# Cross-attention block on eight cores: the inverse softmax sum moves to another PSUM bank, and two of four query projections run in three fp32r passes

## The chip, the cores and the metric

The kernel runs on the 8 NeuronCores of one Trainium2 chip. Each core computes one batch element by itself, with no exchange between the cores. The metric is the device time in microseconds of the slowest core.

## The reference

All arithmetic is fp32. Per batch element x is 256 x 512, the context is 256 x 512, there are 16 heads of 32:

```
x1 = layer_norm(x, ln1_w, ln1_b)
q = x1 @ q_w + q_b;  k = ctx @ k_w + k_b;  v = ctx @ v_w + v_b
attn = softmax(where(mask, q k^T / sqrt(32), min))
hidden = (attn @ v) @ cproj_w + cproj_b + x
y = gelu(layer_norm(hidden, ln2_w, ln2_b) @ fc_w + fc_b)      # 512 -> 2048
out = hidden + y @ proj_w + proj_b                            # 2048 -> 512
```

## The kernel before

Everything is written out by hand in one program per engine, with semaphores between them; there is no planner. SyncE issues every transfer in one fixed order: context, wk, x, wk, wq(0), the four blocks of wv, wq(1), a bias row, wq(2), wq(3), wc, two bias rows, then 32 weight tiles of 256 KB for the two big matrices (STREAM), the last 13 of them into places that earlier weights leave.

**Precision.** A product is made in one of two ways. Plain fp32 operands go to `matmul` as they are. Or both operands are split into a high part (ScalarE copies to fp32r) and a low part (raw minus high, on VectorE or GpSimd), and `three_passes` makes three matmuls in fp32r: high by high, high by low, low by high. Before the change K and Q (`project_k`, `project_q`, L661 and L676) are plain; V, the scores and the big matrices are in three passes. `project_q(g)` makes the transposed queries of four heads (128 rows) for all 256 tokens, in four matmuls of 256 columns; its result sits in PSUM bank 4, 5, 6 or 7 for g = 0 to 3, and is then split by `q_high` (ScalarE) and `q_low` (VectorE).

**Attention.** It runs in 8 units: a unit u is one half of the tokens (128) and one group of four heads. For each unit:
- TensorE, `scores(u)` (L712): 12 small matmuls into banks 0 to 3, a head to each bank.
- VectorE, `scores_out(u)` (L480): masks, scales, and takes the maximum of each head. It first needs the transposes of unit u-2 (`probs` has two buffers).
- ScalarE, `exps(u)` (L338): four exponentials with their sums.
- VectorE, `invert_sums(u)` (L492, L494): reciprocals, spread over 128 columns.
- TensorE, `transpose_probs(u)` (L736) into banks 4 and 5; ScalarE and VectorE copy one bank each (`copy_probs_t`, L345 and L487).
- TensorE, `spread_inverse(u)` (L722): transposes the spread reciprocals into columns 256 to 383 of bank INV_BANK = 0, which is also the bank of the first head's scores. ScalarE copies it out (`copy_inverse`, L352).
- TensorE, `probs_values(u)` (L753) into bank 6; VectorE multiplies by the inverse (`scale_attention`, L500).
- TensorE, `project_c` (L767): the output projection of a group, in plain fp32.

Since the inverse shares bank 0 with scores, `scores(u)` waits until the inverse of unit u-2 has been copied out, and `spread_inverse(u)` waits until VectorE has taken the first head's scores of unit u+1.

**Order ahead of and in attention.** TensorE: K, transposes of x, Q0, part of V(0), scores(0), V(0), Q1, the rest of V(0), scores(1), transpose_probs(0), spread_inverse(0), V(1), Q2, Q3; then for u = 1 to 6: scores(u+1), project_c of unit u-2, probs_values(u-1), spread_inverse(u), transpose_probs(u). ScalarE: q_high(0), exps(0), q_high(1), exps(1), copy_probs_t(0), copy_inverse(0), q_high(2), q_high(3), then for each u exps(u+1), copy_inverse(u), copy_probs_t(u). VectorE: q_low(0), scores_out(0), invert_sums(0), q_low(1), copy_values(0), scores_out(1), copy_probs_t(0), copy_values(1), q_low(2), q_low(3), invert_sums(1), then for each u scores_out(u+1), scale_attention(u-1), invert_sums(u+1), copy_probs_t(u). GpSimd: the four low parts of wv, two additions of a bias to the residual (L304, needed much later), then low parts of tiles (L295).

After attention come the two big products, split into pieces by columns, with TensorE at work throughout.

Of the kernel before, what the change touches and what calls it, by code (L numbers as in the profile page):

```python
# [59 lines left out]
        STREAM.append(("proj", _i - PROJ_LAG))  # L60
READY = 2 * EARLY

OWN = 19


def build(nc, x, ctx_t, mask, cols_in, rows_in, wq, wk, wv, wc, fc, proj, out):
    es = ExitStack()
    with es:
# [16 lines left out]
        normed = sb("normed", [P, QT, D], fp32)  # L85
        xy_at = at(KT * LQ * 4)
        x_aff, y_aff = sb("x_aff", [P, KT, LQ], fp32, xy_at), sb("y_aff", [P, KT, LQ], fp32, xy_at)
        y_hi, y_lo = [sb(n, [P, KT, LQ], fp32r) for n in ("y_hi", "y_lo")]
        ctx_sb = sb("ctx_sb", [P, KT, LK], fp32)
        ctx_hi, ctx_lo = [sb(n, [P, KT, LK], fp32r) for n in ("ctx_hi", "ctx_lo")]  # L90
        q_hi, q_lo, k_hi, k_lo = [sb(n, [P, G, LQ], fp32r) for n in ("q_hi", "q_lo", "k_hi", "k_lo")]
# [36 lines left out]

        w_at = [at(4 * TILE) for _ in range(3)]
        wk_sb, wq_sb = [sb(n, [P, G, KT, P], fp32, o) for n, o in zip(("wk_sb", "wq_sb"), w_at)]  # L130
        w_at.append(at(4 * TILE))
        wv_sb, wv_lo = [sb(n, [P, KT, D], t, w_at[2]) for n, t in (("wv_sb", fp32), ("wv_lo", fp32r))]
        wv_hi = sb("wv_hi", [P, KT, D], fp32r, w_at[3])
        wc_sb = sb("wc_sb", [P, KT, D], fp32)
# [1 line left out]
        for here in w_at:  # L136
# [17 lines left out]
        LAST_BANK = (6, 7)  # L154
        ACC = 4
        PV_BANK = 6
        INV_BANK = 0
        K_BANK = (4, 5, 6, 7)
        Q_BANK = (4, 5, 6, 7)
        V_BANK = 7  # L160
# [3 lines left out]
        Y_BANKS = ((2, 3), (7, 6))  # L164

        names = """cols_loaded mask_loaded v_row_loaded rows_loaded out_stored wc_loaded
            ctx_split_hi ctx_split_lo wv_split_hi wv_split_lo ident_zero ident_ready spark_ready consts mask_line_made mask_mm mask_ready
            tile_split_hi tile_low_dve tile_low_pool
            ln1_stats ln1_mv ln1_var ln1_rstd x_normed x_tr x_aff_act x_aff_dve
            k_mm q_mm v_mm k_split_hi k_split_lo q_split_hi q_split_lo v_copied  # L170
# [103 lines left out]
        @block.gpsimd  # L274
        def _(pool):
            pool.memset(spark[:, :], 1.0).then_inc(s["spark_ready"], 1)
            pool.memset(ident[:, :], 0.0).then_inc(s["ident_zero"], 1)
            pool.wait_ge(s["ident_zero"], 1)
            pool.affine_select(out=ident[:, :], in_=ident[:, :], compare_op=ALU.not_equal, fill=1.0,
                               base=0, pattern=[[-1, P]], channel_multiplier=1).then_inc(s["ident_ready"], 1)  # L280
            pool.memset(mhalf[:, :], -0.5).then_inc(s["consts"], 1)

            pool.wait_ge(s["consts"], 1)
            for t in range(QT):
                pool.wait_ge(s["ln1_var"], t + 1)
                pool.tensor_tensor(rstd[:, t:t + 1], var_eps[:, t:t + 1], mhalf[:, 0:1], ALU.pow).then_inc(s["ln1_rstd"], 1)

            for k in range(KT):
                pool.wait_ge(s["wv_split_hi"], k + 1)
                pool.tensor_tensor(wv_lo[:, k], wv_sb[:, k], wv_hi[:, k].bitcast(fp32), ALU.subtract).then_inc(s["wv_split_lo"], 1)  # L290

            def tile_low(j):
                hi, lo, raw = tiles[j]
                pool.wait_ge(s["tile_split_hi"], j - EARLY + 1)
                pool.tensor_tensor(lo[:], raw[:], hi[:].bitcast(fp32), ALU.subtract).then_inc(s["tile_low_pool"], 1)  # L295

            def ln2_rstd(t):
                pool.wait_ge(s["ln2_var"], t + 1)
                pool.tensor_tensor(rstd[:, t:t + 1], var_eps[:, t:t + 1], mhalf[:, 0:1], ALU.pow).then_inc(s["ln2_rstd"], 1)

            pool.wait_ge(s["rows_loaded"], 16)
            pool.wait_ge(s["x_normed"], QT)
            for t in range(QT):
                pool.tensor_tensor(res[:, t, :], res[:, t, :], c_bias, ALU.add).then_inc(s["cb_added"], 1)  # L304
            tile_low(EARLY)
            tile_low(EARLY + 1)

            def add_proj_bias(t):

                pool.wait_ge(s["y_normed"], QT)  # L310
                pool.tensor_tensor(res[:, t, :], res[:, t, :], p_bias, ALU.add).then_inc(s["pb_added"], 1)

            ln2_rstd(0)
            tile_low(READY - 1)
            ln2_rstd(1)
            for j in range(READY, len(STREAM)):
                if not low_on_dve(j):
                    tile_low(j)
                if j == READY + 3:
                    add_proj_bias(0)  # L320
                if j == READY + 7:
                    add_proj_bias(1)

        @block.scalar
        def _(act):
# [23 lines left out]
            def copy_inverse(u):  # L349
                act.wait_ge(s["inv_tr"], u + 1)  # L350
                need(act, "att_made", u - 1)
                act.activation(inv_t[:, u % 2, :], psum[:, INV_BANK, LK:LK + P], ACT.Copy).then_inc(s["inv_copied"], 1)  # L352

            def affine_y(t):

# [38 lines left out]
            def wv_high(k):  # L394
                act.wait_ge(wv_loaded[k], 16)
                act.activation(wv_hi[:, k], wv_sb[:, k], ACT.Copy).then_inc(s["wv_split_hi"], 1)

            ctx_high(0)
            ctx_high(1)
            act.wait_ge(s["cols_loaded"], 16)  # L400
# [12 lines left out]
            wv_high(3)  # L413
            q_high(0)
            exps(0, range(GH))
            q_high(1)
            exps(1, range(GH))
            copy_probs_t(0, 0)
            copy_inverse(0)
            q_high(2)  # L420
            q_high(3)
            for u in range(1, UNITS - 1):
                exps(u + 1, range(GH))
                copy_inverse(u)
                copy_probs_t(u, 0)
                if 2 <= u < 4:
                    tile_high(EARLY + u - 2)
            copy_probs_t(UNITS - 1, 0)
# [21 lines left out]
        def _(dve):  # L450
# [135 lines left out]
            invert_sums(0)  # L586
            q_low(1)
            copy_values(0)
            scores_out(1)
            copy_probs_t(0)  # L590
            copy_values(1)
# [49 lines left out]
        def _(pe):  # L641
# [23 lines left out]
            def project_q(g):  # L665

                if g < 3:
                    pe.wait_ge(s["k_split_lo"], g + 1)
                else:
                    pe.wait_ge(s["v_copied"], KC)  # L670
                out_q = psum[:, Q_BANK[g], 0:LQ]
                pe.wait_ge(wq_loaded[g], 16)
                pe.wait_ge(s["x_aff_act"], 1)
                pe.wait_ge(s["x_aff_dve"], 1)
                for k in range(KT):
                    ins = nc.tensor.matmul(out_q, wq_sb[:, g, k, :], x_aff[:, k, :], start=(k == 0), stop=(k == KT - 1))  # L676
                ins.then_inc(s["q_mm"], 1)

            def project_v(t, ks=range(KT)):
                cut = slice(t * P, (t + 1) * P)  # L680
# [14 lines left out]
            def scores(u):  # L695

                t, g = unit(u)
                pe.wait_ge(s["q_split_hi"], g + 1)
                pe.wait_ge(s["k_split_lo"], g + 1)
                if u == 0:  # L700
                    pe.wait_ge(s["x_aff_act"], 1)
                    pe.wait_ge(s["x_aff_dve"], 1)
                    pe.wait_ge(s["mask_ready"], 1)
                need(pe, "scores_taken", u * GH)
                need(pe, "inv_copied", u - 1)
                passes = ((q_hi, k_hi), (q_hi, k_lo), (q_lo, k_hi))
                for n, (a, b) in enumerate(passes):
                    if a is q_lo:
                        pe.wait_ge(s["q_split_lo"], g + 1)
                    for hh in range(GH):  # L710
                        part = slice(hh * HD, (hh + 1) * HD)
                        ins = nc.tensor.matmul(psum[:, hh, 0:LK], a[part, g, t * P:(t + 1) * P], b[part, g, :],  # L712
                                               start=(n == 0), stop=(n == len(passes) - 1))
                        if n == len(passes) - 1:
                            ins.then_inc(s["scores_mm"], 1)

            def spread_inverse(u):

                pe.wait_ge(s["inv_spread"], u + 1)
                need(pe, "inv_copied", u)  # L720
                pe.wait_ge(s["scores_taken"], min((u + 1) * GH + 1, UNITS * GH))
                nc.tensor.transpose(psum[:, INV_BANK, LK:LK + P], inv_wide[:, u % 2].rearrange("p h d -> p (h d)"),  # L722
                                    ident[:, :]).then_inc(s["inv_tr"], 1)

            def transpose_probs(u, pairs=range(2)):
# [14 lines left out]
            def probs_values(u):  # L740

                t, g = unit(u)
                if u == 0:
                    pe.wait_ge(s["v_copied"], KC)
                    pe.wait_ge(s["q_split_lo"], G - 1)

                need(pe, "att_made", u)
                pe.wait_ge(s["probs_t_act"], u + 1)
                pe.wait_ge(s["probs_t_dve"], u + 1)
                for c in range(KC):  # L750
                    for hh in range(GH):
                        dims = slice(hh * HD, (hh + 1) * HD)
                        ins = nc.tensor.matmul(psum[dims, PV_BANK, 0:P], values[:, c, (g * GH + hh) * HD:(g * GH + hh + 1) * HD],  # L753
                                               probs_t[:, u % 2, hh, c, :], start=(c == 0), stop=(c == KC - 1))
                ins.then_inc(s["pv_mm"], 1)
# [111 lines left out]
            for u in range(1, UNITS - 1):  # L867
                scores(u + 1)
                if u >= 2:
                    project_c((u - 2) // G, [(u - 2) % G])  # L870
                probs_values(u - 1)
                spread_inverse(u)
                transpose_probs(u)
            project_c(1, [1])
            transpose_probs(UNITS - 1)
            spread_inverse(UNITS - 1)
# [73 lines left out]
```

## Time and profile before

| what | us |
|---|---|
| median of 2 runs | 111.32 (110.90 and 111.74) |
| the profiled execution, device time | 111.42 |
| its slowest core (core 7), span from first to last instruction | 109.6 |
| the other seven cores, span | 107.9 to 108.8 |
| TensorE busy on core 7 | 102.3 (93%) |
| ScalarE, VectorE, GpSimd busy | 65.0, 60.9, 37.2 |

The span of the slowest core and 1.8 us around it make the device time. The profile below is of core 7.

### The profile page before, as it was taken

Reading aid. Unit: us, or ns where it says so; the run is one execution under the profiler, and the core shown is the slowest. Engines: PE = TensorE matmul, PEld = TensorE weight load, DVE = VectorE, ACT = ScalarE, POOL = GpSimd, SP = SyncE. Lnnn points to the kernel's source line nnn. Section 1 sums busy time; section 2 is a strip of 40 time slices with the busy share of each in tenths; the row PEclk is TensorE's granted clock in tenths of the full one; section 3 lists DMA queues with packets and bytes.
Section 4 is the critical chain, followed back from the end, with each engine's and each line's share of the span. In section 5 each row is a group of like instructions: output and inputs, shape, how many; then the busy total and the mean of one; then the engine's idle time right before and its main releaser. Section 6 shows DMA issues by size and latency. Waiting matters only on the chain.

```text
span 109.6 us, 2227 instructions; the slowest of 8 cores (107.9 to 109.6 us)
## 1 busy us (share of the span) xinstructions
PE 102.3 (93%) x783; PEld 82.9 (76%) x783; DVE 60.9 (56%) x178; ACT 65.0 (59%) x175; POOL 37.2 (34%) x36
## 2 busy tenths in 40 slices
PE   6996999999985999999999999999999999999990
PEld 6984976878854385556565989999999999999880
DVE  0225863575256746979983787898556333211161
ACT  5220486729119578867939789998666666322200
POOL 3001349400800004400010606999996444400000
PEclk9999999999999599999999999999999999999999
DMA  1999999999999999610000003840000000000005
GB/s 61 213 198 328 333 297 237 291 358 371 321 280 310 302 306 324 228 59 0 0 6 0 0 3 90 257 134 4 0 0 0 0 9 0 0 0 0 0 0 191
DMA packets 7932, 15.10 MB, mean 138 GB/s; under 512 B 1010, under 2 KB 1266, under 8 KB 7794
## 3 DMA queue, kind: packets, MB, share of 16 engines
q1 hardware_dynamic: 7922, 14.97, 44.4%
q8 instruction: 6, 0.10, 0.4%
q14 instruction: 4, 0.03, 0.1%
HBM read 14.44 MB, written 0.52 MB: 137 GB/s over the span
## 4 chain that ended last, share of the span: by engine, by line
PE 77%; DMA 7%; ACT 7%; DVE 2%; SPq 2%; issue 2%; ACTq 0%
DMA wk_sb<-wk 7%; PE psum L676 6%; PE psum L816 6%; PE psum L817 6%; PE psum L767 6%; PE psum L818 6%; PE psum L647 6%; PE psum L646 6%; PE psum L645 6%; ACT probs L338 6%; PE psum L798 5%; PE psum L712 5%; PE psum L736 4%; PE psum L661 3%; PE psum L753 3%; PE psum L689 2%
## 5 line engine op out<-in xcount | busy, mean ns | idle before, releaser
L295 POOL TENSOR_TENSOR w_proj_lo<-w_proj_raw,w_proj_hi 128x512 fp32r<-128x512 f32 x15 | 21.6, 1453 | 24.7 <-ACT w_proj_hi L372 24.7
L338 ACT ACTIVATE probs<-probs,negmax 128x256 f32<-128x256 f32 x32 | 15.9, 497 | 8.0 <-DVE negmax L480 8.0
L521 DVE TENSOR_TENSOR h_lo<-psum,h_hi 128x256 fp32r<-128x256 f32 (+1 forms) x19 | 7.3, 382 | 17.3 <-ACT psum L382 16.9
L381 ACT ACTIVATE h_hi<-psum,cols 128x256 fp32r<-128x256 f32 (+1 forms) x19 | 8.4, 443 | 13.3 <-PE psum L647 12.6
L647 PE MATMUL psum<-y_hi,w_fc_lo 128*128 128x256 f32 x52 | 14.7, 283 | 0.0
L646 PE MATMUL psum<-y_lo,w_fc_hi 128*128 128x256 f32 x52 | 14.7, 283 | 0.0
L645 PE MATMUL psum<-y_hi,w_fc_hi 128*128 128x256 f32 x52 | 14.6, 282 | 0.0
L528 DVE TENSOR_TENSOR w_fc_lo<-w_fc_raw,w_fc_hi 128x512 fp32r<-128x512 f32 x12 | 11.8, 981 | 1.8 <-ACT w_fc_hi L372 0.8
L480 DVE CUSTOM_DVE_ANT_0 probs<-psum,mask_row 128x256 f32<-128x256 f32 x32 | 11.7, 420 | 0.9 <-PE psum L712 0.9
L816 PE MATMUL psum<-w_proj_hi,h_hi 128*128 128x512 f32 x30 | 12.1, 403 | 0.0
L817 PE MATMUL psum<-w_proj_lo,h_hi 128*128 128x512 f32 x30 | 11.8, 395 | 0.0
L818 PE MATMUL psum<-w_proj_hi,h_lo 128*128 128x512 f32 x30 | 11.7, 389 | 0.0
L645 PEld LDWEIGHTS psum<-y_hi,w_fc_hi 128*128 128x128 f32 x52 | 9.9, 191 | 0.6
L646 PEld LDWEIGHTS psum<-y_lo,w_fc_hi 128*128 128x128 f32 x52 | 9.9, 191 | 0.5
L372 ACT ACTIVATE w_proj_hi<-w_proj_raw 128x512 fp32r<-128x512 f32 x16 | 10.0, 634 | 0.0
L647 PEld LDWEIGHTS psum<-y_hi,w_fc_lo 128*128 128x128 f32 x52 | 9.9, 191 | 0.0
L767 PE MATMUL psum<-wc_sb,att 128*128 128x512 f32 x16 | 9.6, 694 | 0.0
L661 PE MATMUL psum<-ctx_sb,wk_sb 128*128 128x256 f32 x32 | 7.8, 387 | 1.0 <-DMA wk_sb<-wk 1.0
L736 PE MATMUL psum<-ident,probs 128*128 128x128 f32 x64 | 8.6, 274 | 0.0
L372 ACT ACTIVATE w_fc_hi<-w_fc_raw 128x512 fp32r<-128x512 f32 x13 | 8.2, 639 | 0.0
L382 ACT ACTIVATE psum<-psum,cols 128x256 f32<-128x256 f32 (+1 forms) x19 | 7.8, 413 | 0.0
L736 PEld LDWEIGHTS psum<-ident,probs 128*128 128x128 f32 x64 | 7.1, 141 | 1.0 <-issue 0.9
(91 smaller groups left out, 190.4 us busy)
## 6 DMA issues: line engine op xcount, KB each, us to landing
w_fc_raw<-fc SPq DMA_DIRECT2D x16, 256.0 KB, 12.3
w_proj_raw<-proj SPq DMA_DIRECT2D x16, 256.0 KB, 12.4
wk_sb<-wk SPq DMA_DIRECT2D x4, 256.0 KB, 6.2
wq_sb<-wq SPq DMA_DIRECT2D x4, 256.0 KB, 9.3
wv_sb<-wv SPq DMA_DIRECT2D x4, 256.0 KB, 7.1
wc_sb<-wc SPq DMA_DIRECT2D x1, 1024.0 KB, 14.2
ctx_sb<-ctx_t SPq DMA_DIRECT2D x2, 256.0 KB, 4.2
res<-x SPq DMA_DIRECT2D x2, 256.0 KB, 6.9
```

Of the source, the lines that this page charges most:

```text
L295: pool.tensor_tensor(lo[:], raw[:], hi[:].bitcast(fp32), ALU.subtract).then_inc(s["tile_low_pool"], 1)
L338: act.activation(probs[:, u % 2, hh, :], probs[:, u % 2, hh, :], ACT.Exp, bias=negmax[:, u % 2, hh:hh + 1], scale=-1.0, accum_out=sums[:, ...
L372: act.activation(hi[:], raw[:], ACT.Copy).then_inc(s["tile_split_hi"], 1)
L528: dve.tensor_tensor(lo[:], raw[:], hi[:].bitcast(fp32), ALU.subtract).then_inc(s["tile_low_dve"], 1)
L645: nc.tensor.matmul(bank, a_hi, b_hi, start=(n == 0), stop=False)
L646: nc.tensor.matmul(bank, a_hi, b_lo, start=False, stop=False)
L647: ins = nc.tensor.matmul(bank, a_lo, b_hi, start=False, stop=(n == len(parts) - 1))
L736: ins = nc.tensor.transpose(psum[:, PT_BANKS[pair], col:col + P], probs[:, u % 2, 2 * pair + n, c * P:(c + 1) * P], ident[:, :])
L767: ins = nc.tensor.matmul(psum[:, C_BANK, :], att[:, t, g], wc_sb[:, g], start=(g == 0), stop=(g == G - 1))
L816: nc.tensor.matmul(acc, h_hi[:, i % 4, tokens], hi[:, :], start=(i == 0), stop=False)
L817: nc.tensor.matmul(acc, h_hi[:, i % 4, tokens], lo[:, :], start=False, stop=False)
L818: ins = nc.tensor.matmul(acc, h_lo[:, i % 4, tokens], hi[:, :], start=False, stop=end)
```

## The change

- The inverse of units 0 to 6 goes to bank 6 (PV_BANK, columns 256 to 383); only unit 7's stays in bank 0. The waits follow: scores no longer wait for `copy_inverse`; `spread_inverse(u)` waits for scale_attention(u-1) and no longer for the scores of the next unit; `probs_values(u)` waits until the inverse of its own unit has been copied; and Q2, whose result is in bank 6 too, waits for copy_inverse(0).
- In the loop TensorE makes transpose_probs(u) ahead of spread_inverse(u), and ScalarE copy_probs_t ahead of copy_inverse.
- Q2 and Q3 run in three fp32r passes. The normed and scaled input x_aff is split by two ScalarE copies (`x_high`, 128x512 each) and two VectorE subtractions (128x512 each); wq(2) and wq(3) are split by one ScalarE copy and one GpSimd subtraction each.
- The new instructions' places: ScalarE exps(0), **x_high(0)**, q_high(1), **x_high(1)**, **wq_high(2)**, exps(1), copy_probs_t(0), copy_inverse(0), **wq_high(3)**, q_high(2). VectorE copy_values(0), **x_lo(0)**, **x_lo(1)**, scores_out(1). GpSimd: after wv's low parts, **wq_lo(2)**, **wq_lo(3)**, then the bias additions.
- 17 tiles of the stream have a place of their own, not 19, so that tiles 19 and 20 wait until Q3 is made; before, tiles 21 and 22 did.

```diff
-OWN = 19
+OWN = 17
...
+        wq_lo = sb("wq_lo", [P, G, KT, P], fp32r, w_at[1])
+        wq_hi = sb("wq_hi", [P, G, KT, P], fp32r, w_at[4])
...
-        INV_BANK = 0
+        INV_BANK = [PV_BANK] * (UNITS - 1) + [0]
...
+            for g in (2, 3):
+                pool.wait_ge(s["wq_split_hi"], g - 1)
+                pool.tensor_tensor(wq_lo[:, g], wq_sb[:, g], wq_hi[:, g].bitcast(fp32), ALU.subtract).then_inc(s["wq_split_lo"], 1)
...
             q_high(0)
             exps(0, range(GH))
+            x_high(0)
             q_high(1)
+            x_high(1)
+            wq_high(2)
             exps(1, range(GH))
             copy_probs_t(0, 0)
             copy_inverse(0)
+            wq_high(3)
             q_high(2)
             q_high(3)
             for u in range(1, UNITS - 1):
                 exps(u + 1, range(GH))
+                copy_probs_t(u, 0)
                 copy_inverse(u)
-                copy_probs_t(u, 0)
...
             copy_values(0)
+            for n in range(2):
+                half = slice(2 * n, 2 * n + 2)
+                dve.wait_ge(s["x_split_hi"], n + 1)
+                dve.tensor_tensor(x_lo[:, half, :], x_aff[:, half, :], x_hi[:, half, :].bitcast(fp32),
+                                  ALU.subtract).then_inc(s["x_split_lo"], 1)
             scores_out(1)
...
+                if Q_BANK[g] == PV_BANK:
+                    pe.wait_ge(s["inv_copied"], 1)
...
+                pe.wait_ge(s["x_split_lo"], 2)
+                pe.wait_ge(s["wq_split_lo"], g - 1)
+                three_passes(out_q, [(wq_hi[:, g, k, :], wq_lo[:, g, k, :], x_hi[:, k, :], x_lo[:, k, :])
+                                     for k in range(KT)]).then_inc(s["q_mm"], 1)
...
                 need(pe, "scores_taken", u * GH)
-                need(pe, "inv_copied", u - 1)
...
-                need(pe, "inv_copied", u)
-                pe.wait_ge(s["scores_taken"], min((u + 1) * GH + 1, UNITS * GH))
+                if u < UNITS - 1:
+                    need(pe, "att_made", u)
+                else:
+                    pe.wait_ge(s["scores_taken"], UNITS * GH)
...
                 need(pe, "att_made", u)
+                pe.wait_ge(s["inv_copied"], min(u + 1, UNITS - 1))
...
                 probs_values(u - 1)
+                transpose_probs(u)
                 spread_inverse(u)
-                transpose_probs(u)
```

## Rows read from the trace of the kernel before

**Rows 1.** Spans and granted TensorE clock by core, fastest, next slowest and slowest.

```profile
core 5: 108.8 us, clock 1.000
core 6: 107.9 us, clock 1.000
core 7: 109.6 us, clock 0.984
```

**Rows 2.** The page's chain that ended last, by engine.

```profile
PE 77%; DMA 7%; ACT 7%; DVE 2%; SPq 2%; issue 2%; ACTq 0%
```

**Rows 3.** TensorE's timeline: start, us, operation, [idle before <- releaser].

```profile
27.68 3.61 PE L676 MATMUL psum<-x_aff,wq_sb 128*128 128x256 f32 x16
...
35.43 0.57 PE L712 MATMUL psum<-k_hi,q_hi 32*128 32x256 f32 x4 [1.08 <-ACT inv_t L352]
```

**Rows 4.** Waits between engines, 15 to 75 us: total, times, longest.

```profile
PE psum L712 <- ACT inv_t L352: 1.7, 4, 1.1
```

**Rows 5.** VectorE's timeline in attention, units 6 and 7.

```profile
47.58 0.68 DVE L487 COPY probs_t<-psum 128x512 f32<-128x512 f32 x1
...
48.23 0.42 DVE L480 CUSTOM_DVE_ANT_0 probs<-psum,mask_row 128x256 f32<-128x256 f32 x1
...
51.81 0.43 DVE L480 CUSTOM_DVE_ANT_0 probs<-psum,mask_row 128x256 f32<-128x256 f32 x1
```

**Rows 6.** Stretches of core 7: length, busy time of each engine, granted clock, DMA.

```profile
34.00:36.00 2.00, 0.92 (x13) 0.71 (x13) 1.06 (x6) 1.76 (x8) 0.00 (x0) 0.87 1.06 309
36.00:38.00 2.00, 2.00 (x11) 0.63 (x6) 1.66 (x9) 1.04 (x5) 0.00 (x0) 0.50 0.97 298
```

**Rows 7.** The first of these stretches on core 0.

```profile
34.00:36.00 2.00, 0.92 (x17) 0.65 (x14) 1.06 (x6) 1.86 (x8) 0.00 (x0) 1.00 1.06 313
```

**Rows 8.** TensorE's timeline in the first big product, three passes apart.

```profile
68.60 0.28 PE L645 MATMUL psum<-y_hi,w_fc_hi 128*128 128x256 f32 x1
...
68.95 0.28 PE L645 MATMUL psum<-y_hi,w_fc_hi 128*128 128x256 f32 x1
```

**Rows 9.** Splitting instructions of 128x512 by line: ns min/median/max, first and last start.

```profile
L396 ACT ACTIVATE wv_hi<-wv_sb x4: 619/620/626, 14.6 to 17.0; 128x512 fp32r<-128x512 f32 x4
L290 POOL TENSOR_TENSOR wv_lo<-wv_sb,wv_hi x4: 1267/1284/1292, 15.3 to 19.2; 128x512 fp32r<-128x512 f32 x4
L561 DVE TENSOR_TENSOR ctx_lo<-ctx_sb,ctx_hi x2: 691/692/694, 4.6 to 7.6; 128x512 fp32r<-128x512 f32 x2
L528 DVE TENSOR_TENSOR w_fc_lo<-w_fc_raw,w_fc_hi x12: 682/1052/1335, 66.0 to 90.0; 128x512 fp32r<-128x512 f32 x12
```

**Rows 10.** ScalarE's timeline from 22 to 32 us.

```profile
22.50 0.48 ACT L332 ACTIVATE q_hi<-psum,cols 128x256 fp32r<-128x256 f32 x1 [0.65 <-PE psum L676]
24.47 0.51 ACT L338 ACTIVATE probs<-probs,negmax 128x256 f32<-128x256 f32 x1 [1.49 <-DVE negmax L480]
...
26.45 0.57 ACT L345 ACTIVATE probs_t<-psum 128x512 f32<-128x512 f32 x1
26.93 0.26 ACT L352 ACTIVATE inv_t<-psum 128x128 f32<-128x128 f32 x1
29.61 0.47 ACT L332 ACTIVATE q_hi<-psum,cols 128x256 fp32r<-128x256 f32 x1 [2.42 <-PE psum L676]
31.34 0.47 ACT L332 ACTIVATE q_hi<-psum,cols 128x256 fp32r<-128x256 f32 x1 [1.25 <-PE psum L676]
```

**Rows 11.** SyncE's issue of wq(2) and wq(3), and the landing of wq's four transfers.

```profile
10.08 1.26 SPq L229 DMA_DIRECT2D wq_sb<-wq x2
...
DMA to landing us min/median/max: 7.2/9.3/10.4
```

**Rows 12.** VectorE's timeline from 23 to 33 us.

```profile
23.41 0.68 DVE L556 TENSOR_TENSOR values<-psum,rows 128x512 f32<-128x512 f32 x1
24.01 0.42 DVE L480 CUSTOM_DVE_ANT_0 probs<-psum,mask_row 128x256 f32<-128x256 f32 x1
...
32.59 0.42 DVE L480 CUSTOM_DVE_ANT_0 probs<-psum,mask_row 128x256 f32<-128x256 f32 x1
```

**Rows 13.** Timelines of VectorE and GpSimd, both splitting from SBUF at once.

```profile
81.52 1.33 DVE L528 TENSOR_TENSOR w_fc_lo<-w_fc_raw,w_fc_hi 128x512 fp32r<-128x512 f32 x1
...
76.37 7.64 POOL L295 TENSOR_TENSOR w_proj_lo<-w_proj_raw,w_proj_hi 128x512 fp32r<-128x512 f32 x5
```

More of the change, by code:

```diff
@@ L87, in build @@
         x_aff, y_aff = sb("x_aff", [P, KT, LQ], fp32, xy_at), sb("y_aff", [P, KT, LQ], fp32, xy_at)
-        y_hi, y_lo = [sb(n, [P, KT, LQ], fp32r) for n in ("y_hi", "y_lo")]
+        xy = [at(KT * LQ * 4) for _ in range(2)]
+        x_hi, x_lo = [sb(n, [P, KT, LQ], fp32r, o) for n, o in zip(("x_hi", "x_lo"), xy)]
+        y_hi, y_lo = [sb(n, [P, KT, LQ], fp32r, o) for n, o in zip(("y_hi", "y_lo"), xy)]
         ctx_sb = sb("ctx_sb", [P, KT, LK], fp32)
@@ L130, in build @@
         wk_sb, wq_sb = [sb(n, [P, G, KT, P], fp32, o) for n, o in zip(("wk_sb", "wq_sb"), w_at)]
-        w_at.append(at(4 * TILE))
+        w_at += [at(4 * TILE) for _ in range(2)]
+        wq_lo = sb("wq_lo", [P, G, KT, P], fp32r, w_at[1])
+        wq_hi = sb("wq_hi", [P, G, KT, P], fp32r, w_at[4])
         wv_sb, wv_lo = [sb(n, [P, KT, D], t, w_at[2]) for n, t in (("wv_sb", fp32), ("wv_lo", fp32r))]
@@ L166, in build @@
         names = """cols_loaded mask_loaded v_row_loaded rows_loaded out_stored wc_loaded
-            ctx_split_hi ctx_split_lo wv_split_hi wv_split_lo ident_zero ident_ready spark_ready consts mask_line_made mask_mm mask_ready
+            ctx_split_hi ctx_split_lo wv_split_hi wv_split_lo wq_split_hi wq_split_lo x_split_hi x_split_lo ident_zero ident_ready spark_ready consts mask_line_made mask_mm mask_ready
             tile_split_hi tile_low_dve tile_low_pool
@@ L351, in copy_inverse @@
                 need(act, "att_made", u - 1)
-                act.activation(inv_t[:, u % 2, :], psum[:, INV_BANK, LK:LK + P], ACT.Copy).then_inc(s["inv_copied"], 1)
+                act.activation(inv_t[:, u % 2, :], psum[:, INV_BANK[u], LK:LK + P], ACT.Copy).then_inc(s["inv_copied"], 1)
             def affine_y(t):
@@ L396, in wv_high, with wq_high, x_high @@
                 act.activation(wv_hi[:, k], wv_sb[:, k], ACT.Copy).then_inc(s["wv_split_hi"], 1)
+            def wq_high(g):
+                act.wait_ge(wq_loaded[g], 16)
+                act.activation(wq_hi[:, g], wq_sb[:, g], ACT.Copy).then_inc(s["wq_split_hi"], 1)
+            def x_high(n):
+                act.wait_ge(s["x_aff_dve"], 1)
+                act.activation(x_hi[:, 2 * n:2 * n + 2, :], x_aff[:, 2 * n:2 * n + 2, :], ACT.Copy).then_inc(s["x_split_hi"], 1)
             ctx_high(0)
@@ L670, in project_q @@
                     pe.wait_ge(s["v_copied"], KC)
+                if Q_BANK[g] == PV_BANK:
+                    pe.wait_ge(s["inv_copied"], 1)
                 out_q = psum[:, Q_BANK[g], 0:LQ]
[L672 to L677, printed above, removed]
+                if g < 2:
+                    pe.wait_ge(wq_loaded[g], 16)
+                    pe.wait_ge(s["x_aff_act"], 1)
+                    pe.wait_ge(s["x_aff_dve"], 1)
+                    for k in range(KT):
+                        ins = nc.tensor.matmul(out_q, wq_sb[:, g, k, :], x_aff[:, k, :], start=(k == 0), stop=(k == KT - 1))
+                    ins.then_inc(s["q_mm"], 1)
+                    return
+                pe.wait_ge(s["x_split_lo"], 2)
+                pe.wait_ge(s["wq_split_lo"], g - 1)
+                three_passes(out_q, [(wq_hi[:, g, k, :], wq_lo[:, g, k, :], x_hi[:, k, :], x_lo[:, k, :])
+                                     for k in range(KT)]).then_inc(s["q_mm"], 1)
             def project_v(t, ks=range(KT)):
@@ L719, in spread_inverse @@
                 pe.wait_ge(s["inv_spread"], u + 1)
-                need(pe, "inv_copied", u)
-                pe.wait_ge(s["scores_taken"], min((u + 1) * GH + 1, UNITS * GH))
-                nc.tensor.transpose(psum[:, INV_BANK, LK:LK + P], inv_wide[:, u % 2].rearrange("p h d -> p (h d)"),
+                if u < UNITS - 1:
+                    need(pe, "att_made", u)
+                else:
+                    pe.wait_ge(s["scores_taken"], UNITS * GH)
+                nc.tensor.transpose(psum[:, INV_BANK[u], LK:LK + P], inv_wide[:, u % 2].rearrange("p h d -> p (h d)"),
                                     ident[:, :]).then_inc(s["inv_tr"], 1)
```

## The prediction

> **What bounds the kernel now.** First the cores [rows 1]: the profiled one, core 7, is 0.8 us longer than the next slowest and the only one with a mean clock under 1. Its device time of 111.42 us is the span of 109.6 and 1.8 around it, and lies 0.1 above the median of the runs shown (111.32), so the sum below is made against 111.42. Then the chain that ended last [rows 2]: 77% of the span is TensorE. Outside attention, TensorE is the bound: what ends Q3 later moves everything behind it by as much, unless attention takes it up.
>
> Then TensorE around the change [rows 3]: Q2 and Q3 start at 27.68 without an idle time and take 3.61 us; after them comes attention, where scores(3) waits 1.08 us for the copy of the inverse. Four such waits together are 1.7 us [rows 4]. They look like the thing to win. But VectorE says otherwise [rows 5]: copy_probs_t ends at 48.26 and scores_out starts at 48.23, back to back, and the next scores_out of a unit starts at 51.81, 3.58 later. This is a loop through two engines that TensorE isn't in: scores_out(u), exps(u) on ScalarE, invert_sums(u) and copy_probs_t(u-1) on VectorE behind it in its order, then scores_out(u+1). The change leaves this loop as it is.
>
> Last the clock [rows 6]: on core 7 the granted clock falls between 34 and 36 us, a stretch in which TensorE worked 0.92 of 2 us, and from 36 to 38 it is 0.50 throughout, 1.2 GHz. Core 0 worked the same 0.92 us and kept 2.4 GHz [rows 7]. So a sparse stretch there brings a fall on one core of eight, and 0.8 us on the slowest span.
>
> **The passes.** In plain fp32 the 16 records of Q2 and Q3 are 8 matmuls, 3.61 us in all, the last ending at 31.29. In fp32r one k takes three passes in 68.95 - 68.60 = 0.35 us [rows 8], so each projection is 12 x 0.117 = 1.40, and the last pass ends 0.28 after its start. Had all operands been ready at 27.68, Q3 would end at 27.68 + 23 x 0.117 + 0.28 = 30.65: **0.64 saved**.
>
> **ScalarE's four copies.** One of 128x512 costs 0.62 [rows 9]. x_high(0) falls into the idle 0.65 ahead of q_high(1); x_high(1) and wq_high(2), 1.24 together, into the 1.49 ahead of exps(1) [rows 10]. wq(2) and wq(3) are issued by 11.34 and land at most 10.4 later [rows 11], so by 21.8, before the copy at 23.5. These three cost nothing; without that cover each would cost up to 0.62 on the next exps. wq_high(3) stands behind copy_inverse(0), ahead of q_high(2), in an idle 2.42: its price is below.
>
> **VectorE's two subtractions, the step that decides.** They stand ahead of scores_out(1), which today starts at 24.01 back to back with copy_values(0) [rows 12]. There is no gap here: VectorE's idle time comes only after scores_out(1) and copy_probs_t(0). Alone one takes 0.69 [rows 9], two 1.35 with the small overlap of starts. But GpSimd's wq_lo(2) starts at about 24.15 (x_high(1) 22.9 to 23.5, wq_high(2) to 24.07), and when both engines split from SBUF the subtraction takes 1.05 in the median and 1.33 at most, and five of GpSimd's take 7.64, 1.53 each for 1.28 alone [rows 9, 13]. The first is mostly alone (0.7), the second with GpSimd (1.1): **scores_out(1) 1.8 later**; ends 1.35 and 2.66 (two at 1.33).
>
> The Trainium skill, SBUF — State Buffer, in the section "Who interferes with whom", calls the pair of ports that VectorE and GpSimd share an exclusive lock, held for the whole instruction, while the loser fully blocks. The trace's 1.33 is 0.64 above the 0.69 alone, less than a whole 1.28 of GpSimd. By a lock held throughout, the second subtraction would start after GpSimd's, as in the last rival below.
>
> **The new wait.** Q2 now waits for copy_inverse(0). Today scores_out(1) at 24.01 leads to exps(1) at 24.47, copy_probs_t(0) at 26.45 and copy_inverse(0) from 26.93 to 27.19 [rows 10], ready for TensorE at about 27.3, with 0.4 to spare. Shifted by 1.8 it ends at 29.0, and Q2 starts at 29.1 instead of 27.68, a stall of 1.4. Behind it on TensorE are Q3, scores(2), probs_values(0) and transposes; ScalarE's q_high(2) and, by VectorE's order, q_low(3), invert_sums(1) and scores_out(2) wait for that.
>
> **Q3's weights.** wq_high(3) comes after copy_inverse(0): 0.55 more, 0.08 to GpSimd, 1.28 for wq_lo(3), 0.1 to TensorE. Q3 starts at 27.19 + 1.8 + 0.55 + 0.08 + 1.28 + 0.1 = 31.0, half a microsecond after Q2's last pass has started (30.5), and ends 11 x 0.117 + 0.28 = 1.56 later, at 32.56 against 31.29: **+1.3**. So the shift is the delay of scores_out(1) less 0.5, from +0.8 to +2.1 for its two ends. The 0.64 is inside this sum.
>
> **Attention.** scores_out(2) follows the end of Q3 at 1.3 now (32.59 after 31.29 [rows 10, 12]) through q_high(3), q_low(3) and invert_sums(1), none of them changed: it starts at 33.9. From there the loop of 3.58 runs on. Call that start T. TensorE today starts scores(3) at T + 2.84, VectorE can take them from T + 3.58. Without the wait, TensorE goes through transposes(1), then spread_inverse(1) waits for scale_attention(0) behind scores_out(2) (T + 1.7), and scores(3) starts near T + 2.0: earlier, and of no use, as VectorE is the later one. In later units scale_attention is done while TensorE is still in the transposes that now come first; the added wait of probs_values(u) for its own inverse is hidden by scores and project_c of the next unit (over 1 us). Bounds: 0 to -0.3, and that in unit 3 of core 7 alone, where the scores of 35.43 at the low clock (about 1.0 us, an estimate from the 0.57 of the first four matmuls [rows 3]) reach VectorE at 36.4, behind T + 3.58 = 36.2. I take **0**; the order of copy_probs_t and copy_inverse, 0 too, since the second pair of transposes waits for VectorE's copy. If VectorE's cover were gone, the 1.7 us of waits would be won, the first rival.
>
> **The rest, one answer.** GpSimd's bias additions move 4 us back; they are needed some 20 us later. Tile 19 is issued after Q3, about 1 us later than now, into a queue that is full (DMA share 0.97 to 1.06 [rows 6]); its first use is beyond 60 us. The bank of the inverse, the shared buffers x_hi and y_hi: nothing. What comes after attention shifts whole.
>
> **Sum**: 111.42 + 1.3 = **112.7 us**, 1.2% above the median.
>
> **Rivals.** (a) *The gains are real*: the subtractions find a gap after all, Q3 ends 0.64 earlier and the waits for the inverse are won: 111.42 - 0.64 - 1.7 = 109.1. For it speak the 1.08 and 1.7 [rows 3, 4]; against it the order on VectorE and the loop [rows 5, 12]. Chance 0.05. (b) *The same shift, but the clock no longer falls*, since TensorE no longer waits for the inverse behind 34 us; the 0.8 by which core 7 stands out goes: 111.9. Chance 0.18. (c) *Slower by over 2%*: between 27.8 and 31.0 TensorE works 1.4 of 3.2 us, as sparsely as before the fall on core 7. If the clock falls there as well, Q3 at 1.2 GHz takes 1.4 more on the path: 112.7 + 1.4 = 114.1. It decides from the point where the clock is 0.5 at 31 us on the core that is slowest. For it: core 7's fall; against: core 0's same load without one [rows 6, 7]. Chance 0.15. (d) *The ports are held for whole instructions*: wq_lo(2) gets in between, scores_out(1) comes 0.69 + 1.28 + 0.69 = 2.66 later, so +2.1: 113.5. Against: no subtraction of twelve took longer than 1.34 [rows 9]. Chance 0.10. The page named above is what this one rests on. (e) That the passes don't pay is no rival of its own: it is the forecast.
>
> **How the numbers follow.** Forecast 0.52. A measurement of this kernel tells about 2% from no change, 109.1 to 113.5. Faster: most of (a), 0.03. Slower: (c) and a part of (d) and of the forecast's upper end, 0.18. Within: 0.79. The range leaves out (a) and the last of (c) with (d): from 111.1 (shift 0.8 with clock gain, 111.4, less 0.3 in unit 3) to 114.4 (c with 0.3 more of contention).
>
> **What the profile after would show.** VectorE's x_lo at 24.0 and 24.7, the second over 1 us; scores_out(1) at 25.8; TensorE idle ahead of Q2 for over 1 us, released by ScalarE's inv_t, and ahead of Q3 for 0.5, released by GpSimd's wq_lo; the end of Q3 near 32.6; scores_out 3.58 apart from there to unit 7, with idle time of TensorE ahead of spread_inverse; the undisturbed cores 1.3 above their 107.9 to 108.8. The prediction is wrong if Q2 starts before 28.5, if the units are closer than 3.5 us, or if the clock behaves differently on the slowest core.

## The result, and the profile after

| | before | after |
|---|---|---|
| median | 111.13 us (12 runs) | 112.21 us (13 runs) |
| lowest | 110.65 | 111.85 |
| ratio | 1 | 1.0092, 95% interval 1.0070 to 1.0114 |
| the profiled execution, its slowest span | 111.42, 109.6 | 112.25, 110.4 |

The kernel became 0.9% slower, clear of the noise and within the 2% of "no change". The forecast was 112.7, range 111.1 to 114.4. A few executions that are far slower than the others of the same kernel, some of them with a whole die at a low clock, are left out of the ratios and of the counts of cores further down.

The median counts the slowest of eight cores, and a core whose clock fell is a different thing from one that was kept waiting, so the cores come first: the profiled one after the change is core 4 [rows 1 for before].

```profile
core 4: 110.4 us, clock 0.995
...
core 7: 109.5 us, clock 0.996
...
die 0 (median of its cores): 109.8 us, clock 1.000
```

The chain that ended last, by engine, answers to [rows 2]:

```profile
PE 76%; DMA 7%; issue 5%; POOL 3%; DVE 2%; SPq 2%; ACT 2%; DVEq 0%; POOLq 0%
```

GpSimd has come into it with 3%: wq_lo, ahead of Q3. In the profiled executions the undisturbed cores (those with a mean clock over 0.99) went from 108.5 in the median to about 110.0, 1.5 us more, while the slowest went from 109.6 to 110.4, 0.8 more. The difference between the two is that core 7 of before, with its stretch at half clock, has no counterpart after.

To lay executions and cores over each other I count from scores_out(0), the start of VectorE's first unit, which the change doesn't touch: 19.31 before on core 7, 19.55 after on core 4. VectorE, GpSimd and ScalarE of core 4 (start, us, operation, [idle before <- releaser]) answer to [rows 10, 12]:

```profile
24.25 2.38 DVE L611 TENSOR_TENSOR x_lo<-x_aff,x_hi 128x512 fp32r<-128x512 f32 x2
...
24.85 1.78 DVE L611 TENSOR_TENSOR x_lo<-x_aff,x_hi 128x512 fp32r<-128x512 f32 x1
...
26.55 0.41 DVE L499 CUSTOM_DVE_ANT_0 probs<-psum,mask_row 128x256 f32<-128x256 f32 x1
...
34.72 0.42 DVE L499 CUSTOM_DVE_ANT_0 probs<-psum,mask_row 128x256 f32<-128x256 f32 x1
...
24.33 1.75 POOL L297 TENSOR_TENSOR wq_lo<-wq_sb,wq_hi 128x512 fp32r<-128x512 f32 x1 [3.66 <-ACT wq_hi L407]
30.32 1.29 POOL L297 TENSOR_TENSOR wq_lo<-wq_sb,wq_hi 128x512 fp32r<-128x512 f32 x1 [4.24 <-ACT wq_hi L407]
...
29.47 0.26 ACT L359 ACTIVATE inv_t<-psum 128x128 f32<-128x128 f32 x1
29.63 0.62 ACT L407 ACTIVATE wq_hi<-wq_sb 128x512 fp32r<-128x512 f32 x1
...
33.47 0.48 ACT L339 ACTIVATE q_hi<-psum,cols 128x256 fp32r<-128x256 f32 x1 [1.46 <-PE psum L671]
```

The two x_lo take 2.38 us, the wq_lo beside them 1.75 where the same instruction later takes 1.29. They are not slowed evenly. The two told apart (ns min/median/max, first and last start):

```profile
L611 DVE TENSOR_TENSOR x_lo<-x_aff,x_hi x2: 682/1231/1780, 24.3 to 24.9; 128x512 fp32r<-128x512 f32 x2
```

The first takes 0.68, as it does alone, and ends at 24.93. GpSimd's wq_lo(2), begun at 24.33, ends at 26.08, which is 1.15 after that. The second x_lo, begun at 24.85, takes 1.78 and ends at 26.63, 0.55 after wq_lo(2). The two engines took turns.

scores_out(1) starts 7.00 after scores_out(0), where it was 4.70: 2.30 later. The inverse's copy ends at 29.73, and ScalarE's split of wq(3) stands right behind it. On TensorE both halves of the price are seen, against the unbroken 3.61 of [rows 3]. The last line of these is in the loop and is taken up further down.

```profile
27.68 0.39 PE L723 MATMUL psum<-wv_hi,ctx_lo 128*128 128x512 f32 x1
29.82 0.36 PE L669 MATMUL psum<-x_hi,wq_hi 128*128 128x256 f32 x1 [1.76 <-issue]
...
31.76 0.36 PE L669 MATMUL psum<-x_hi,wq_hi 128*128 128x256 f32 x1 [0.27 <-POOL wq_lo L297]
...
36.53 0.30 PE L755 MATMUL psum<-ident,inv_wide 128*128 128x128 f32 x1 [0.95 <-DVE att L519]
```

The 1.76 ahead of Q2 is put down to "issue"; the copy of the inverse that ended 0.09 earlier names the releaser. Q3 waits for GpSimd. Then scores_out(2) comes 15.17 after scores_out(0), against 13.28 before: **+1.89**.

VectorE's loop, which answers to [rows 5]:

```profile
48.22 0.68 DVE L506 COPY probs_t<-psum 128x512 f32<-128x512 f32 x1
...
48.82 0.41 DVE L499 CUSTOM_DVE_ANT_0 probs<-psum,mask_row 128x256 f32<-128x256 f32 x1
...
52.35 0.41 DVE L499 CUSTOM_DVE_ANT_0 probs<-psum,mask_row 128x256 f32<-128x256 f32 x1
```

From the start of probs_t's copy to scores_out it is 0.60 now and was 0.65 (47.58 to 48.23). Starts on this engine overlap the instruction ahead by 0.08; before, VectorE sat 0.05 per unit waiting for TensorE's scores, which in turn had waited for the copy of the inverse. TensorE of the kernel before, core 7, ahead of that same unit:

```profile
47.50 0.39 PE L712 MATMUL psum<-k_hi,q_hi 32*128 32x256 f32 x4 [0.19 <-ACT inv_t L352]
```

The units come every 3.52 or 3.53, on every core, not 3.58: five of them, **-0.28**. That leaves 1.6 of the 1.89; the 0.1 to the 1.5 of the undisturbed cores is a remainder that was not traced.

### The profile page after: what moved, and what is told of

It is laid out like the page before. It is cut to its first block, busy times and chain, and to the rows that moved or that the text cites. A ratio compares the mean times of both kernels' runs of the same rounds, so it can differ in the third digit from the quotient of the medians.

```text
span 110.4 us, 2250 instructions; the slowest of 8 cores (109.5 to 110.4 us)
## 1 busy us (share of the span) xinstructions
PE 102.6 (93%) x791; PEld 83.3 (75%) x791; DVE 62.2 (56%) x180; ACT 66.9 (61%) x179; POOL 40.2 (36%) x38
## 4 chain that ended last, share of the span: by engine, by line
PE 76%; DMA 7%; issue 5%; POOL 3%; DVE 2%; SPq 2%; ACT 2%; DVEq 0%; POOLq 0%
PE psum L801 7%; DMA wk_sb<-wk 7%; PE psum L669 7%; PE psum L671 7%; PE psum L670 6%; PE psum L850 6%; PE psum L851 6%; PE psum L852 6%; PE psum L769 6%; PE psum L832 5%; PE psum L787 4%; PE psum L685 3%; PE psum L703 3%; PE psum L743 3%; POOL wq_lo L297 3%
## 5 line engine op out<-in xcount | busy, mean ns | idle before, releaser
L801 PE MATMUL psum<-wc_sb,att 128*128 128x512 f32 x16 | 8.7, 635 | 0.0
L685 PE MATMUL psum<-ctx_sb,wk_sb 128*128 128x256 f32 x32 | 8.4, 408 | 0.3 <-DMA wk_sb<-wk 0.3
```

Source lines behind the costliest of these rows:

```text
L685: ins = nc.tensor.matmul(out_k, wk_sb[:, g, k, :], ctx_sb[:, k, :], start=(k == 0), stop=(k == KT - 1))
L801: ins = nc.tensor.matmul(psum[:, C_BANK, :], att[:, t, g], wc_sb[:, g], start=(g == 0), stop=(g == G - 1))
```

## The experiments

Every kernel was timed beside the kernel before, whose cores are counted here over both rounds of experiments together. "Unit 2" is the start of scores_out(2) after scores_out(0), on the profiled execution's undisturbed cores. It is 13.28 before and 15.17 after; the cores of one kernel agree within 0.05 where nothing else is said. "Low core": its mean clock over the run is under 0.99.

| kernel | x_lo pair | unit 2 | unit | ratio to before (95%) | low cores |
|---|---|---|---|---|---|
| before | - | 13.28 | 3.58 | 1 | 59 of 288 |
| after | 2.38 | 15.17 | 3.52 | 1.0092 (1.0070 to 1.0114) | 1 of 104 |
| x_lo later | 1.28 | 12.90 | 3.52 | 0.9865 (0.9813 to 0.9916) | 0 of 32 |
| no contention | 1.28 | 14.10 | 3.52 | 0.9974 (0.9943 to 1.0005) | 0 of 72 |
| bank alone | - | 13.30 | 3.52 | 0.9895 (0.9843 to 0.9947) | 0 of 32 |
| passes alone | 2.35 | 15.17 | 3.58 | 1.0207 (1.0143 to 1.0271) | 24 of 32 |
| wq(3) earlier | 2.38 | 14.69 | 3.52 | 1.0035 (1.0002 to 1.0068) | 2 of 72 |
| both earlier | 1.80, 2.88 | 13.15, 14.23 | 3.52 | 0.9995 (0.9967 to 1.0022) | 0 of 72 |
| q_low(3) later | 1.28 | 12.30 | 3.52 | 0.9818 (0.9772 to 0.9864) | 0 of 32 |
| passes well placed | 1.28 | 12.88 | 3.58 | 0.9949 (0.9910 to 0.9988) | 10 of 72 |

**The subtractions in VectorE's gap.**

```diff
             copy_values(0)
-            for n in range(2):
-                half = slice(2 * n, 2 * n + 2)
-                dve.wait_ge(s["x_split_hi"], n + 1)
...
             scores_out(1)
             copy_probs_t(0)
+            for n in range(2):
+                half = slice(2 * n, 2 * n + 2)
+                dve.wait_ge(s["x_split_hi"], n + 1)
...
             copy_values(1)
```

> The whole change, but VectorE's two subtractions x_lo stand behind copy_probs_t(0) instead of ahead of scores_out(1). Theory A (the loss is that they delay scores_out(1), and through it exps(1), copy_inverse(0), Q2, wq_high(3), Q3): scores_out(1) comes 4.7 us after scores_out(0) as before the change (7.0 with it), x_lo runs in VectorE's idle time and ends near 27.5, Q2 starts without a stall, Q3 waits 0.1 to 0.3 us for wq_lo(3); scores_out(2) is 12.7 to 12.9 us after scores_out(0), where before has 13.3 and the change 15.2; with the units at 3.52 the undisturbed cores are at 107.6 to 108.0 against 108.5 before, ratio 0.990 to 0.994. Theory B (the passes and splits cost by themselves, through ScalarE's and GpSimd's added work): scores_out(2) stays over 14.5 us after scores_out(0) and the ratio over 1.003.

Theory A holds in its steps. VectorE of core 4:

```profile
24.44 0.41 DVE L499 CUSTOM_DVE_ANT_0 probs<-psum,mask_row 128x256 f32<-128x256 f32 x1
...
25.81 0.69 DVE L506 COPY probs_t<-psum 128x512 f32<-128x512 f32 x1
26.42 1.28 DVE L613 TENSOR_TENSOR x_lo<-x_aff,x_hi 128x512 fp32r<-128x512 f32 x2
28.31 0.69 DVE L575 TENSOR_TENSOR values<-psum,rows 128x512 f32<-128x512 f32 x1 [0.61 <-PE psum L723]
```

scores_out(1) is back at its old distance (4.74), the pair takes 1.28 with GpSimd idle, and there is still 0.61 of idle time behind it. Q2 follows V(1) without a stall. Unit 2 at 12.90 is 2.27 earlier than with the change, and the median 110.15. So the passes do save; their place lost it. The ratio lies below what was expected, by about 0.5 us that the units' starts don't hold: this is the clock, below.

**No splitting at the same time.**

```diff
+            pool.wait_ge(s["x_split_lo"], 2)
             for g in (2, 3):
```

> The whole change, but GpSimd begins wq_lo(2) only when VectorE has made both x_lo, so that the two engines don't split at the same time. Theory A with contention: the pair of x_lo takes 1.35 us instead of 2.38, scores_out(1) comes 6.05 us after scores_out(0), not 7.0, scores_out(2) 14.2 after it, not 15.2; wq_lo(2) ends near 27, before Q2 needs it; ratio to the kernel before 1.000 to 1.003. Rival (the 2.38 has another cause, transfers into SBUF or ScalarE's copy of wq beside it): x_lo stays over 2 us and the ratio at 1.009.

The pair takes 1.28 instead of 2.38, scores_out(1) comes 5.92 after scores_out(0), and unit 2 falls from 15.17 to 14.10. GpSimd and VectorE splitting from SBUF at once cost 1.07 us. The position by itself costs 1.20 (14.10 against the 12.90 of the first experiment), and the passes give 0.38 back: 1.89 in all. The rival is out. The ratio, 0.9974, lies below the expected 1.000 to 1.003; here too no core is low.

**The bank alone.** All four Q in plain fp32, and x_high, x_lo, wq_high and wq_lo left out.

```diff
-                if g < 2:
+                if g < 4:
                     pe.wait_ge(wq_loaded[g], 16)
```

> Only the first half of the change: the inverse in bank 6 with its waits and orders; Q2 and Q3 in plain fp32, nothing split for them. Theory A: Q2 starts at its old time, scores_out(2) 13.3 us after scores_out(0) as before; the units come every 3.52 instead of 3.58, together 0.3 us; undisturbed cores at 108.2, ratio 0.995 to 0.999, with TensorE idle ahead of spread_inverse. Rival (the four waits for the inverse were worth their 1.7 us, and the change's other half hides the gain): units under 3.45, ratio 0.985 to 0.988.

Unit 2 and the unit length are as theory A had them, and part of the wait has only moved: TensorE of core 5 stands 0.95 ahead of the inverse's transpose, nearly as long as it stood ahead of scores(3) [rows 3].

```profile
34.65 0.30 PE L743 MATMUL psum<-ident,inv_wide 128*128 128x128 f32 x1 [0.95 <-DVE att L512]
```

The kernel before had two waits here, the 1.08 and, ahead of the same transpose, this one (core 7):

```profile
33.16 0.30 PE L722 MATMUL psum<-ident,inv_wide 128*128 128x128 f32 x1 [0.73 <-DVE negmax L480]
```

But the ratio, 0.9895, is below both the 0.995 to 0.999 of theory A and above the rival's 0.988: 1.15 us in the median for 0.3 in the units. Most of the rest stands in the last column of the table. In 36 runs of the kernel before, 59 of 288 cores are low, their spans 109.9 in the median against 108.8 for the others. In 29 of the 36 runs there is at least one, and in 28 of these it is the slowest core. The median is 111.85 for the 29 runs and 111.07 for the seven without a low core, so the low cores are worth about 0.6 in the median of all (111.65). In the four runs of the bank alone there is none. The last 0.25 is in neither, and was not traced.

**The passes alone.** The waits and orders around the inverse are those of the kernel before, and Q2 waits for no inverse.

```diff
-        INV_BANK = [PV_BANK] * (UNITS - 1) + [0]
+        INV_BANK = [0] * UNITS
...
-                if Q_BANK[g] == PV_BANK:
-                    pe.wait_ge(s["inv_copied"], 1)
...
+                need(pe, "inv_copied", u - 1)
```

> Only the second half of the change: Q2 and Q3 in three passes with all their splits where the change puts them; the inverse stays in bank 0 with the old waits and orders, so Q2 doesn't wait for copy_inverse(0). Theory A: Q2 starts at about 27.8 without a stall, but Q3 waits for wq_lo(3), since wq_high(3) still stands behind exps(1) and copy_inverse(0) on ScalarE: Q3 ends where the change has it, scores_out(2) is 15.1 to 15.2 after scores_out(0), the units at 3.58; ratio 1.012 to 1.015. Rival C (it is the added wait of Q2 for the inverse that costs): Q3 ends 1 us or more earlier than with the change, scores_out(2) is at most 14.2 after scores_out(0), ratio under 1.006.

One thing was overlooked in the expectation: with the inverse in bank 0, spread_inverse(0) waits for the first of scores_out(1), and it stands ahead of V(1). So the delay of scores_out(1) reaches TensorE even earlier. Core 5, the only one that kept its clock:

```profile
27.84 0.30 PE L752 MATMUL psum<-ident,inv_wide 128*128 128x128 f32 x1 [1.89 <-DVE negmax L499]
...
32.12 0.28 PE L671 MATMUL psum<-x_hi,wq_lo 128*128 128x256 f32 x1
32.49 0.36 PE L669 MATMUL psum<-x_hi,wq_hi 128*128 128x256 f32 x1
```

Q2 needs no inverse here, and yet Q3 starts 12.21 after scores_out(0), and unit 2 comes at 15.17, both where the change has them, since Q3 waits for wq_lo(3) (ended 32.35). So the loss doesn't need the added wait of Q2, and rival C's forecast is out. The experiment doesn't give Q2 an early start, though: with V(1) late, Q2 starts 10.53 after scores_out(0), where the change has 10.27. What Q2's own lateness costs is seen in the next experiment. On the other seven cores the clock fell behind the stall of 1.89; core 0's stretches (length, busy time of each engine, clock, DMA):

```profile
28.00:30.00 2.00, 2.00 (x7) 1.51 (x6) 0.21 (x1) 1.85 (x7) 0.07 (x1) 0.50 1.10 295
30.00:32.00 2.00, 2.00 (x11) 1.71 (x10) 0.60 (x1) 0.00 (x0) 2.00 (x2) 0.66 0.94 296
```

V(1) took 4.3 us instead of 2.8, and unit 2 came at 16.40. That is what makes the ratio 1.0207 where 1.012 to 1.015 was expected.

**The weights of Q3 split earlier.**

```diff
             wq_high(2)
+            wq_high(3)
             exps(1, range(GH))
             copy_probs_t(0, 0)
             copy_inverse(0)
-            wq_high(3)
```

> The whole change, but ScalarE's wq_high(3) stands ahead of exps(1), behind wq_high(2), where ScalarE idles for over 2 us. Theory A: Q2 starts as with the change, held by copy_inverse(0); Q3 follows it without the wait for wq_lo(3) (0.4 us less, Q3's first pass 1.4 after Q2's instead of 1.94); but wq_lo(3) now runs right behind wq_lo(2), beside the second x_lo, so the pair of x_lo may take up to 0.3 longer than 2.38; scores_out(2) 14.7 to 15.0 us after scores_out(0), where the change has 15.2; units 3.52. Rival (the order of wq_high(3) is of no account, Q3's lateness is all Q2's): 15.15 or more.

Unit 2 at 14.69, 0.48 earlier than the change: Q3 no longer waits. The term "Q3's weights" stands, and the late Q2 by itself still keeps unit 2 1.79 behind the 12.90 of the first experiment. The pair x_lo stayed at 2.38 exactly, not longer: the second x_lo had its turn before wq_lo(3) had one.

**Both earlier.** The two edits together.

> x_lo behind copy_probs_t(0) as in the first experiment, and wq_high(3) ahead of exps(1). If contention of VectorE and GpSimd is what stretches x_lo: wq_lo(3) now runs 1.3 to 2.6 us behind wq_lo(2)'s start, beside x_lo, whose pair takes 1.7 to 2.1 instead of 1.28; Q2 stalls 0.2 to 0.5 for it and Q3 no longer waits; scores_out(2) 12.9 to 13.2 us after scores_out(0), no better than the first experiment's 12.9. Rival (no contention of weight there): x_lo 1.28, scores_out(2) at 12.75, 0.15 better.

The cores differ here as in no other kernel. In the profiled execution x_lo takes 1.80 on seven of them and unit 2 is at 13.15, as expected of contention. On core 7 (GpSimd and VectorE in order of time, then TensorE):

```profile
24.89 2.54 POOL L297 TENSOR_TENSOR wq_lo<-wq_sb,wq_hi 128x512 fp32r<-128x512 f32 x2 [3.68 <-ACT wq_hi L407]
...
26.78 1.20 DVE L613 TENSOR_TENSOR x_lo<-x_aff,x_hi 128x512 fp32r<-128x512 f32 x1
27.40 1.72 POOL L311 TENSOR_TENSOR res<-res,rows 128x512 f32<-128x512 f32 x1
27.91 1.76 DVE L613 TENSOR_TENSOR x_lo<-x_aff,x_hi 128x512 fp32r<-128x512 f32 x1
29.08 1.73 POOL L311 TENSOR_TENSOR res<-res,rows 128x512 f32<-128x512 f32 x1
...
29.93 0.36 PE L669 MATMUL psum<-x_hi,wq_hi 128*128 128x256 f32 x1 [1.28 <-DVE x_lo L613]
```

On the others GpSimd sits idle between the weights and the bias additions until the bias rows have landed, which on core 4 is at 28.00; here they had landed already, and the engines took turns throughout: weights to 27.43, x_lo(0) to 27.98, an addition to 29.12, x_lo(1) to 29.67, the other addition to 30.81. Each x_lo ends 0.55 after the instruction of GpSimd that it met, each addition 1.13 or 1.14 after the x_lo that it met. That core is 0.9 longer than the next; a transfer that landed early made it slower. Since the time counts the slowest core, the kernel as a whole gains nothing (0.9995). In each of the nine runs at least one core is at 109.3 or more; that it is late for this reason is shown for core 7 of the profiled one alone.

**Unit 2 without Q3's split.**

```diff
             q_low(2)
-            q_low(3)
             invert_sums(1)
             for u in range(1, UNITS - 1):
                 scores_out(u + 1)
+                if u == 1:
+                    q_low(3)
```

> The first experiment's order, and VectorE's q_low(3) behind scores_out(2), which doesn't need it. If Q3's split is what sets the start of the unit loop: scores_out(2) follows scores(2) instead of q_low(3), 12.2 to 12.4 us after scores_out(0) instead of 12.9; the units stay at 3.52 (q_low(3) fits into VectorE's 0.9 of idle time behind scores_out(2)); undisturbed cores 107.3 to 107.5, ratio 0.979 to 0.985. Rival (q_low(3) comes too late for scores(3)): unit 3 comes over 3.9 after unit 2, and nothing is won.

Unit 2 at 12.30, unit 3 comes 3.54 after it, the cores at 107.0 to 107.6, median **109.44**, ratio 0.9818: the best of all and ahead of both kernels (111.69 for the kernel before beside it, 2.2 more). What comes next is again GpSimd: a copy on VectorE that takes 0.23 elsewhere begins 0.14 behind a bias addition and ends 0.08 after it.

```profile
30.75 1.29 POOL L311 TENSOR_TENSOR res<-res,rows 128x512 f32<-128x512 f32 x1
...
30.89 1.23 DVE L513 COPY inv_wide<-inv_sum 128x128 f32<-128x128 f32 x1
...
32.05 0.42 DVE L499 CUSTOM_DVE_ANT_0 probs<-psum,mask_row 128x256 f32<-128x256 f32 x1
```

**The passes, well placed, with the old bank.** Experiment four with the edit of the first.

> The passes alone (inverse in bank 0, old waits and orders) with x_lo behind copy_probs_t(0). Theory A: scores_out(2) 12.9 us after scores_out(0) against 13.3 before; the units at 3.58; TensorE keeps the old wait of 1.08 us ahead of scores(3), so cores with a mean clock under 0.99 are seen again, as in the kernel before (19 of 104 cores) and unlike the kernels with the bank change (1 of 240 or so); undisturbed cores 0.4 below before's, ratio 0.994 to 0.999. Rival (the bank change has nothing to do with the clock): no low core in 32, ratio about 0.990.

Unit 2 at 12.88, units 3.58, and low cores are back: 10 of 72, and core 4's clock fell just behind TensorE's old wait, which is as in [rows 6]:

```profile
33.00:35.00 2.00, 0.92 (x12) 0.71 (x10) 1.06 (x7) 2.00 (x10) 0.00 (x0) 1.00 0.99 290
35.00:37.00 2.00, 2.00 (x14) 0.86 (x14) 1.95 (x9) 1.05 (x4) 0.00 (x0) 0.57 1.00 296
```

Before, bank alone, passes well placed and x_lo later make a square: the passes are worth 0.4 us at unit 2 in either row, the bank with its waits and orders 0.28 in the units, and the low cores besides (59 of 288 and 10 of 72 with the old bank, 0 of 32 and 0 of 32 with the new). The new bank and the new orders were not tried apart.

## Why the prediction came out as it did

- **Direction and the chain of causes: held.** x_lo ahead of scores_out(1), through exps(1) and copy_inverse(0) to Q2, and on through wq_high(3) and wq_lo(3) to Q3: every link is in the trace, and the kernel that moves x_lo alone takes 2.27 us back. The rule "the shift is the delay of scores_out(1) less 0.5" gives 1.8 for the measured 2.30; it is 1.89.
- **The size of x_lo: the term mis-sized.** 1.8 was taken (0.7 for the first and 1.1 for the second, beside GpSimd), 2.30 measured. The first is right: 0.68. The second took 1.78, since it waited for the whole rest of wq_lo(2). That is rival (d), below. The upper end, 2.66, stood nearer.
- **Attention at 0: mis-sized too.** The two instructions of [rows 5] were read as back to back. They were 0.05 short of it, and TensorE was the later one after all: 0.65 from start to start, where 0.60 is what the engine does when nothing is awaited. Over five units that is -0.28. The large gain of 1.7 (rival a) was rightly left out; most of its wait moved to spread_inverse.
- **The clock.** The forecast kept core 7's fall after the change. Rival (b), given 0.18, is what happened, and with it one of the prediction's own signs of being wrong, a clock that behaves differently on the slowest core: low cores went from 59 of 288 to 1 of 104. The new sparse stretch ahead of Q2 and Q3, on which rival (c) rested, brought at most that one fall in 13 runs. Which property of TensorE's work decides is not shown. The waits of 0.73 and 1.08 behind probs_values(0) became one of 0.95. In the 3 us from the end of probs_values(0), TensorE worked 1.19 before (core 0) and 2.05 after (core 4); in the sparsest 2 us found there it worked 0.92 [rows 6] and 1.05 (the third line), hardly more. The fourth line is the stretch ahead of Q2, the sparsest of all (length, busy time of each engine, clock, DMA; the first line is of the kernel before):

```profile
32.52:35.52 3.00, 1.19 (x9) 1.01 (x10) 2.04 (x12) 2.38 (x10) 0.00 (x0) 1.00 0.99 299
...
34.55:37.55 3.00, 2.05 (x23) 1.58 (x23) 2.03 (x12) 2.37 (x9) 0.00 (x0) 1.00 1.03 319
35.00:37.00 2.00, 1.05 (x15) 0.72 (x17) 1.38 (x9) 1.82 (x7) 0.00 (x0) 1.00 1.03 325
...
28.00:30.00 2.00, 0.24 (x2) 0.21 (x2) 1.21 (x3) 2.00 (x9) 0.00 (x0) 1.00 1.03 310
```

- **The sum.** 1.89 - 0.28 - 0.1 is 1.5 for the undisturbed cores. The median grew by 1.08, so about 0.4 is left for the low cores that are gone, a remainder not far from their 0.6 above. The forecast was 1.3. It was near by luck: a term too small by 0.5 met two gains that were left out. Of the prediction's own cases two came true together, (b) for the clock and (d) for the ports.
- **Ports (rival d): its mechanism is the one in the trace.** It was given 0.10, on the ground that no subtraction of twelve took longer than 1.34. But the length counts from where a subtraction begins, and the longest, the 1.33 of [rows 13], began when GpSimd's instruction was 0.50 under way. It runs from 81.52 to 82.85; GpSimd was at this:

```profile
81.02 1.29 POOL L295 TENSOR_TENSOR w_proj_lo<-w_proj_raw,w_proj_hi 128x512 fp32r<-128x512 f32 x1
```

That ends at 82.31, and the subtraction 0.54 after it; the second x_lo does so 0.55 after wq_lo(2). So the kernel before already had the turns in it. The price of (d), 2.66 for the delay, was too high by 0.36: behind the other engine's end a subtraction takes 0.55, not 0.69, and GpSimd's 1.15, not 1.28, and starts overlap by 0.08. So the delay is 0.68 + 1.15 + 0.55 - 0.08 = 2.30. The Trainium skill, SBUF — State Buffer, "Who interferes with whom", describes the shared pair of ports as an exclusive lock, under which one engine is blocked while the other's instruction runs. The trace agrees: the 24.93, 26.08 and 26.63 of the change, the five turns on core 7 of "both earlier", and the copy of 1.23.

What stays open: why the stretch behind scores(2) costs the clock on one core in five (59 of 288) and the still sparser one ahead of Q2 on at most one in a hundred (1 of 104). Only their positions were changed here, not their lengths one at a time.

## What to carry to other kernels

Idle time in an engine's row isn't a place: look at which instruction stands behind the new one in that engine's order, and follow it through the other engines to the next semaphore of the bound engine; here 1.28 us of work was free behind the next two steps of the same engine and cost 2.3 ahead of them, with GpSimd's turn in it. When a subtraction on VectorE, with both inputs in SBUF, meets one on GpSimd, don't price it by a mean over such cases: take the end of GpSimd's instruction and add 0.55 for 128x512. Then ask what decides whether the two meet, a landing transfer included. A wait of TensorE that costs nothing in the loop may still cost its clock, and with eight cores the median then shows the one core that lost it.

## What the runs showed of the hardware

- VectorE and GpSimd, both reading SBUF, took turns by whole instructions. A subtraction of 128x512 on VectorE that began while GpSimd's ran ended 0.55 us after it (0.68 alone); GpSimd's, begun while VectorE's ran, ended 1.13 to 1.15 after it (1.28 alone).
- Two such subtractions took 1.28 alone, 1.80 with the end of a GpSimd instruction ahead of them, 2.38 with one in between, 2.88 with both.
- A copy of 128x128 from SBUF on VectorE, begun 0.14 behind a bias addition of GpSimd, took 1.23 instead of 0.23 and ended 0.08 after the addition.
- The overlap of starts on VectorE is 0.08; a distance 0.05 longer was a wait that no idle time in the rows named.
- Behind a stall of 1.89 us TensorE's clock was 1.2 GHz on seven cores of eight; behind one of 1.76 in the changed kernel, a little later, it stayed at 2.4 on all eight of the profiled execution.
